# Turning early blocks of A with VectorE and ScalarE instead of TensorE, and taking the row sums out of sweep 5

### Which function is being tuned?

```python
def norm(v): return (v - mean(v)) / sqrt(var(v) + 1e-5)        # over the 64 columns
e = concat(p_u * (diag_u * x[:2048] @ W_u), p_i * (diag_i * x[2048:] @ W_i)) + x
x1 = norm(x + norm(A @ (A.T @ e)) * gamma + beta + x)
y = x1
for W, b in ((W0, b0), (W1, b1), (W2, b2)):
    y = ((A * A) @ y) @ W.T + b
x2 = norm(x1 + y)
x3 = norm(x2 + 1 - 0.1 * x2 - 0.01 * sum(x2 * (A @ x2), axis=1))
deg = sum(A, axis=1) + 1
out = norm(x3 + concat(x3, (A @ x3) / deg) @ W3.T)
```

### Which lines change?

- EARLY has three rows of A instead of two (27 turned blocks, not 19; 73 natural, not 81). They are not transposed on TensorE. VectorE's transpose works within squares of 32 x 32: for half of a block (DIRECT = 2 of 4 partition groups of the result) it transposes and moves at once with eight instructions, for the other half one instruction transposes in place order into `squares_sb`, and ScalarE's eight copies move the squares to their partitions.
- VectorE's row sums in sweep 0 go. The last column of x2 is replaced by ones in the operand of sweep 5 (x2's own last column is kept apart), so that this column of A @ x2 holds the row sums. The rows of x2 add up to nothing, so the last term of the dot product of x2 and A @ x2 is the product of the two sums over the other 63 columns; the projection of sweep 5 with unit + others adds it in. The degrees are made chunk by chunk in sweep 5's finish.
- x isn't loaded: it comes out of the first dense products with a unit matrix, from its transpose; ScalarE copies it out. The weights are centred up front.
- The NEXT steps of three rows get a bank each (the two of `transposed` are free now) and only the last column's are held back.

```diff
-EARLY = {0: range(0, NC), 1: range(1, NC)}
+EARLY = {0: range(0, NC), 1: range(1, NC), 2: range(2, NC)}
+Q = 32
+DIRECT = 2
+W_USER, W_CENTRE, W_ITEM, W_L1_2, W_SELF, W_NEIGH, W_L1_0, W_L1_1, W_UNIT = range(9)
+W_DEGREE = W_USER
+N_CENTRED = 6
+LAST = D - 1
-PROJECT = {0: W_UNIT, 1: W_UNIT, 5: W_UNIT, 2: W_L1_0, 3: W_L1_1, 4: W_L1_2, 6: W_NEIGH}
+PROJECT = {0: W_UNIT, 1: W_UNIT, 5: W_DEGREE, 2: W_L1_0, 3: W_L1_1, 4: W_L1_2, 6: W_NEIGH}
-HELD_COLUMNS = 2
+HELD_COLUMNS = 1
...
-        natural = [j for j in (E_ORDER if i == 0 else range(NC)) if j not in rows]
-        starts = {1 + 4 * q: r for q, r in enumerate(rows)}
-        turning = []
+        natural = [j for j in ([5, 1, 6, 2, 7, 3, 8, 4, 9] if i == 0 else range(NC)) if j not in rows]
+        loaded_at = {1 + 2 * q if i == 0 else 2 * q: r for q, r in enumerate(rows)}
+        used_at = {min(3 + 2 * q, len(natural) - 1) + (i == 0) * 3: r for q, r in enumerate(rows)}
+        number = {}
         for at, j in enumerate(natural):
-            if at in starts:
-                r = starts[at]
+            if at in loaded_at:
+                r = loaded_at[at]
                 early[r, i] = load(1, r, i)
-                turns.append(dict(I=r, J=i, buf=early[r, i], steps=[]))
-                turning += [(at, len(turns) - 1, 0), (at + 1, len(turns) - 1, 1), (at + 2, len(turns) - 1, 2)]
-            while turning and turning[0][0] <= at:
-                _, t, what = turning.pop(0)
-                r = turns[t]["I"]
-                if what < 2:
-                    turns[t]["steps"].append(len(steps))
-                    add(0, i, i, r, TURN, "slot", turns[t]["buf"], t, what)
-                else:
-                    add(0, i, i, r, THIS, "turned", turn=t)
+                turns.append(early[r, i])
+                number[r] = len(turns) - 1
             add(0, i, i, j, THIS, "slot", load(0, i, j))
+            if at in used_at:
+                r = used_at[at]
+                add(0, i, i, r, THIS, "turned", turn=number[r])
             if at >= 3 and waiting and i < NC - HELD_COLUMNS:
                 add(0, **waiting.pop(0))
-        assert not turning
...
+        squares_sb = partial[:, 2 * TC:2 * TC + 2, :].rearrange("p a b -> p (a b)").rearrange(
+            "p (q r s u) -> p q r s u", q=TC, r=TC, s=P // Q - DIRECT)
+        def quarter(block, s):
+            return block.rearrange("p a (b s u) -> p a b s u", b=TC, u=Q)[:, :, :, s, :]
...
+        def next_bank(n):
+            m = next_number[n]
+            return (acc_next + tr)[m] if m < len(EARLY) else acc_next[m % 2]
...
+            for g, c in enumerate(E_ORDER):
+                act.wait_ge(dense_done, g + 1)
+                x_at = 0 if c * TC >= USERS // P else 1
+                nc.scalar.copy(feat[X_BUF][:, c * TC:(c + 1) * TC, :], dense_banks[g][:, :, x_at, :]).then_inc(x_copied, 1)
+            act.dma_start(w_sb[:, W_DEGREE, :], weights[:, 9, :]).then_inc(degree_loaded, 16)
             for t in range(len(turns)):
+                act.wait_ge(turn_in_place_done, t + 1)
                 if t >= 2:
                     act.wait_ge(steps_done, turned_use[t - 2] + 1)
-                for r in range(TC):
-                    if r % 2 == 0:
-                        act.wait_ge(turn_row_done, t * TC // 2 + r // 2 + 1)
-                    else:
-                        act.wait_ge(steps_done, turns[t]["steps"][r // 2] + 1)
-                    tile = turns[t]["I"] * TC + r
-                    nc.scalar.activation(turned_sb[t % 2][:, r, :], tr[r % 2][:], ACT.Copy,
-                                         accum_out=rowsum[:, turns[t]["J"], tile:tile + 1]).then_inc(turn_row_copied, 1)
+                for s in range(DIRECT, P // Q):
+                    for c in range(P // Q):
+                        last = nc.scalar.copy(
+                            quarter(turned_sb[t % 2], c)[s * Q:(s + 1) * Q].rearrange("p r q v -> p q r v"),
+                            squares_sb[c * Q:(c + 1) * Q, :, :, s - DIRECT, :])
+                last.then_inc(turn_moved, 1)
...
-            pe.wait_ge(weights_loaded, 32)
-            for q in range(HALF):
-                if q in (0, HALF // 2):
-                    pe.wait_ge(xT_loaded[0 if q == 0 else 1], 16)
-                for h in range(2):
-                    t = h * HALF + q
-                    g = 2 * (q // 8) + h
-                    w = W_USER if t < USERS // P else W_ITEM
-                    part = slice(h * D, h * D + D)
-                    last = nc.tensor.matmul(dense_banks[g][:, q % 8 * D:q % 8 * D + D], xT_sb[part, q * P:(q + 1) * P],
-                                            w_sb[part, w, :], start=True, stop=True)
-                    if t == E_GROUPS[g][-1]:
-                        last.then_inc(dense_done, 1)
+            pe.wait_ge(weights_centred, 1)
+            for g in range(NC // 2):
+                if g in (0, 1, 3):
+                    pe.wait_ge(xT_loaded[(g + 1) // 2], 16)
+                if g >= 3:
+                    pe.wait_ge(e_ready, 2 * (g - 3) + 2)
+                for q in range(TC):
+                    for h in range(2):
+                        part = slice(h * D, h * D + D)
+                        first = W_USER if (h * NC // 2 + g) * TC < USERS // P else W_CENTRE
+                        last = nc.tensor.matmul(dense_banks[2 * g + h][:, q, :, :], xT_sb[part, (g * TC + q) * P:(g * TC + q + 1) * P],
+                                                w_sb[part, first:first + 2, :].rearrange("p w d -> p (w d)"), start=True, stop=True)
+                        if q == TC - 1:
+                            last.then_inc(dense_done, 1)
...
                 if st["source"] == "turned":
-                    pe.wait_ge(turn_row_copied, (st["turn"] + 1) * TC)
+                    pe.wait_ge(turn_direct_done, st["turn"] + 1)
+                    pe.wait_ge(turn_moved, st["turn"] + 1)
...
-                if part == TURN:
-                    for r in (2 * st["half"], 2 * st["half"] + 1):
-                        row = st["turn"] * TC + r
-                        if row >= 2:
-                            pe.wait_ge(turn_row_copied, row - 1)
-                        for q in range(TC):
-                            last = nc.tensor.transpose(tr[r % 2][:, q * P:(q + 1) * P], a[:, q, r * P:(r + 1) * P], eye_sb[:])
-                        if r % 2 == 0:
-                            last.then_inc(turn_row_done, 1)
...
+                if degrees is not None:
+                    row_sums, dst = degrees
+                    link(V.tensor_scalar(dst, row_sums, 1.0, None, ALU.add))
+                    link(V.reciprocal(dst, dst))
...
-            def sum_rows(st):
-                b = bufs[st["buf"]]
+            def turn(t):
+                b = bufs[turns[t]]
+                block = slot_sb[b["slot"]]
                 dve.wait_ge(slot_loaded[b["slot"]], 16 * b["loads"])
-                V.tensor_reduce(rowsum[:, st["I"], st["J"] * TC:(st["J"] + 1) * TC], slot_sb[b["slot"]][:], AX.X, ALU.add).then_inc(rowsums_done, 1)
+                if t >= 1:
+                    dve.wait_ge(turn_moved, t)
+                V.transpose(squares_sb, block.rearrange("p q (r s u) -> p q r s u", r=TC, u=Q)[:, :, :, DIRECT:, :]).then_inc(turn_in_place_done, 1)
+                if t >= 2:
+                    dve.wait_ge(steps_done, turned_use[t - 2] + 1)
+                for s in range(DIRECT):
+                    for c in range(P // Q):
+                        last = V.transpose(quarter(turned_sb[t % 2], c)[s * Q:(s + 1) * Q].rearrange("p r q v -> p q r v"),
+                                           quarter(block, s)[c * Q:(c + 1) * Q])
+                last.then_inc(turn_direct_done, 1)
...
                 if s == 5:
                     x2 = feat[RESIDUAL[s]][:, rows, :]
-                    link(V.tensor_scalar(h2[:], x2, 0.9, 1.0, ALU.mult, ALU.add))
+                    link(V.tensor_scalar(h2[:, :, 0:LAST], x2[:, :, 0:LAST], 0.9, 1.0, ALU.mult, ALU.add))
+                    link(V.tensor_scalar(h2[:, :, LAST], x2_last[:, rows], 0.9, 1.0, ALU.mult, ALU.add))
                 dve.wait_ge(projected, n + 1)
                 if s == 0:
                     last = V.tensor_copy(dst, src)
                 elif s == 1:
-                    centre(src)
+                    link(V.tensor_copy(h1[:], src))
+                    spread()
                     link(normed(h0[:]))
                     link(V.tensor_tensor(h0[:], h0[:], vec4(V_GAMMA), ALU.mult))
                     link(V.tensor_tensor(h0[:], h0[:], vec4(V_BETA), ALU.add))
...
                     link(V.tensor_tensor(h1[:], src, h0[:], ALU.add))
                     spread(meanwhile)
-                    last = normed(dst)
+                    link(V.scalar_tensor_tensor(x2_last[:, rows], h1[:, :, LAST], float(D) ** 0.5, r4[:], ALU.mult, ALU.mult))
+                    last = V.scalar_tensor_tensor(dst[:, :, 0:LAST], h1[:, :, 0:LAST], float(D) ** 0.5,
```

(173 more changed lines are left out.)

11 lines of the change are left out of this document (4 added, 7 removed).

### Where does the old version spend its time?

How to read it: one execution, slowest core, us unless ns; L and a number is a source line. 1 busy time by engine, 2 the same in 40 slices (tenths; PEclk the granted TensorE clock), 3 DMA queues, 4 the chain that set the end, 5 groups by cost and what they waited for, 6 DMA issues and landing times.

```text
span 1331.7 us, 15342 instructions
## 1 busy us (share of the span) xinstructions
PE 1312.5 (99%) x6512; PEld 516.9 (39%) x6512; DVE 451.8 (34%) x669; ACT 449.6 (34%) x373; POOL 50.7 (4%) x55
## 2 busy tenths in 40 slices
PE   7999999999999999999999999999999999999997
PEld 4343444433333333444334444333333444433332
DVE  6777667754222232110011010132111533211323
ACT  1121211212344489655566564045573000000000
POOL 0000000011000000000000000000000000000001
PEclk9999999999999999999999999999999999999999
DMA  9999999999999999998799995899749999979996
GB/s 380 421 421 421 421 421 422 421 420 421 421 421 422 420 406 422 334 324 312 256 377 351 318 325 191 310 422 360 257 160 389 421 392 314 321 252 368 421 420 252
DMA packets 72323, 483.60 MB, mean 363 GB/s; under 512 B 12992, under 2 KB 13248, under 8 KB 13760
## 3 DMA queue, kind: packets, MB, share of 16 engines
q1 hardware_dynamic: 66400, 481.06, 91.9%
q10 hardware_dynamic: 5856, 1.56, 0.5%
HBM read 481.29 MB, written 1.31 MB: 362 GB/s over the span
## 4 chain that ended last, share of the span: by engine, by line
PE 91%; DMA 6%; issue 1%; SPq 1%; DVE 0%; POOLq 0%; POOL 0%; DVEq 0%
PE acc L532 42%; PE acc_next L521 26%; PE acc_next L532 18%; DMA slot<-in_A_natural 4%; DMA slot<-in_A_transposed 2%; PE nat L547 2%; PE transposed L506 2%; SPq L399 1%; PE transposed L570 0%; PE transposed L559 0%; POOLq L284 0%; SPq L386 0%; POOL row_rstd L455 0%; SPq L384 0%; SPq L382 0%
## 5 line engine op out<-in xcount | busy, mean ns | idle before, releaser
L532 PE MATMUL acc<-slot,features 128*64 128x512 f32 x2720 | 625.2, 596 | 5.1 <-DMA slot<-in_A_natural 5.1
L432 ACT ACTIVATE slot<-slot 128x2048 f32<-128x2048 f32 x210 | 394.4, 1905 | 353.7 <-PE acc L532 139.9
L521 PE MATMUL acc_next<-slot,features 128*128 128x512 f32 x792 | 346.2, 595 | 0.0
L532 PEld LDWEIGHTS acc<-slot,features 128*64 128x64 f32 x2720 | 186.2, 137 | 356.4 <-issue 346.5
L532 PE MATMUL acc_next<-slot,features 128*64 128x512 f32 x1144 | 266.2, 593 | 0.0
L521 PEld LDWEIGHTS acc_next<-slot,features 128*128 128x128 f32 x792 | 148.5, 190 | 186.2 <-issue 181.6
L627 DVE TENSOR_TENSOR acc_sb<-acc,partial 128x512 f32<-128x512 f32 x47 | 32.5, 691 | 457.3 <-issue 201.2
L653 DVE TENSOR_REDUCE rowsums_then_x3T<-slot 128x4 f32<-128x2048 f32 x81 | 180.4, 2280 | 7.1 <-DMA slot<-in_A_natural 6.4
L532 PEld LDWEIGHTS acc_next<-slot,features 128*64 128x64 f32 x1144 | 80.6, 137 | 157.8 <-issue 155.0
L420 ACT ACTIVATE partial<-transposed 128x512 f32<-128x512 f32 x76 | 44.7, 594 | 210.1 <-PE transposed L506 210.1
L455 POOL TENSOR_TENSOR row_rstd<-row_square_sum,minus_half 128x4 f32<-128x4 f32 x50 | 50.4, 1008 | 1277.6 <-DVE row_square_sum L599 1277.6
(11 more groups left out here) (58 smaller groups left out, 214.1 us busy)
## 6 DMA issues: line engine op xcount, KB each, us to landing
slot<-in_A_transposed SPq DMA_DIRECT2D x375, 1024.0 KB, 10.3
slot<-in_A_natural SPq DMA_DIRECT2D x81, 1024.0 KB, 27.2
partial<-in_xT SPq DMA_DIRECT2D x2, 640.0 KB, 5.5
out<-features ACTq DMA_DIRECT2D x10, 128.0 KB, 17.5
slot<-in_x SPq DMA_DIRECT2D x1, 1024.0 KB, 8.0
weights_sb<-in_weights SPq DMA_DIRECT2D x2, 128.0 KB, 2.9
slot<-in_x SPq DMA_DIRECT2D x1, 256.0 KB, 8.2
vectors_sb<-in_vecs ACTq DMA_DIRECT2D x1, 160.0 KB, 5.0
```

The costliest lines, as they stand in the source:

```text
L432: nc.scalar.activation(slot_sb[bufs[dst]["slot"]][:], source[:], ACT.Square).then_inc(squares_done, 1)
L521: last = nc.tensor.matmul(bank[:], feats[:, st["J"] * TC + q, low:low + 2, :].rearrange("p b d -> p (b d)"), a[:, q, :], start=NEXT in fir ...
L532: last = nc.tensor.matmul(bank[half, :], x_op[:, st["J"] * TC + q, :], a[:, q, :], start=part in first and q < 2, stop=ends_here and q >= 2)
```

### How long did it take before?

| | |
|---|---|
| time, median of 3 (lowest to highest) | 1333.66 us (1333.37 to 1333.82) |
| profiled execution | 1333.62 us, span 1331.7 us |
| TensorE busy | 1312.5 us, 99% |
| VectorE / ScalarE busy | 451.8 us, 34% / 449.6 us, 34% |
| chain that ended last | PE 91%, DMA 6%, issue 1% |
| blocks loaded | 81 natural, 375 transposed, 1 MB each |

### Faster or slower?

The edit saved 0.99% of the run time.

| | before | after |
|---|---|---|
| time, median of 4 | 1333.68 us | 1320.57 us |
| ratio, 95% interval | | 0.9901 (0.9889 to 0.9913) |
| span of the profiled execution | 1331.7 us | 1317.6 us |
| TensorE busy | 1312.5 us | 1272.6 us |
| TensorE not busy (span less busy) | 19.2 us | 45.0 us |

The kernel is 13.1 us faster (1.0%). TensorE lost 39.9 us of work, and 25.8 us of that came back as idle time.

The account below looks back on a forecast made before the run. It took the DMA stream and TensorE as nearly equal limits in sweep 0, and TensorE alone behind it. An earlier end of sweep 0 (10 us) plus products done ahead (15 us) gave 25 us off: 1309 us, range 1299 to 1325.

Parts of the forecast that it names:

- The stream is the floor of sweep 0: Sweep 0: it needs a hundred 1,048,576-byte blocks at 421 GB/s, 249 us of DMA, which the change doesn't shorten.
- Sweep 0 ends near 260, where the old kernel ended it near 270: End of sweep 0: comes 10 us earlier once the transposes leave TensorE.
- 3 were said for x: Stream of sweep 0: no longer loading x (1.3 MB) shortens it by 3 us.
- the 5 that were allowed: End of sweep 0: the last block lands near 255 us and the sweep ends near 260.
- 258 us of work and 12 us of waits: Old kernel's sweep 0 on TensorE: transposes, 113 products and small ones, plus waits, ending near 270 us.
- price of a product, 1.84 us: TensorE: a product is 8 matmuls of 0.23 us (625.2 / 2720), 1.84 us.
- 21 instead of 13 products, 15 us: TensorE's slack in sweep 0: 21 instead of 13 products of sweep 1 fit before its end, 15 us off.
- The remaining 16 us of the 41.5 turn into waits for the DMA: TensorE: 16 of the 41.5 us of removed transposes become waits for the DMA instead of gain.
- A turn takes "about 6 us" of VectorE: VectorE: half in place 1.2 us, eight transposes about 0.6 us each; about 6 us a turn, 162 in all.
- The way to the other side: VectorE transposes f32 at half rate, 12 us a turn, setting sweep 0: about 1384 us; slower by over 0.2% had chance 0.12.
- VectorE's and ScalarE's turning fits into 25 us a column: Sweep 0: VectorE's turns and ScalarE's eight copies of about 0.6 us each both fit into 25 us a column.
- the added work of sweep 5 hides and the tail stays: Sweep 5: its added operations hide under the lags, and the tail stays as it was.

### Why was the prediction right, and which terms were off?

It forecast 1309 us (1299 to 1325), faster; 1320.57 us was measured. The direction and the mechanism held, the size was twice too large: 25 us forecast, 13.1 measured (14.1 by the spans of the traces). Of the 10.9 us between forecast and traces 7.4 are the end of sweep 0 and 3.5 the products done ahead.

**The main cause.** Sweep 0 can't end before its hundred 1 MB blocks have landed, and the old kernel's TensorE already ended it 3.2 us behind the last of them. So the 41.5 us of transposes taken off TensorE there come back as time only in two ways: sweep 0 ends 2.6 us earlier (its last block lands 3.9 us earlier, as less is loaded ahead of it, and 1.3 us more of TensorE's work stand behind it), and eight more products of sweep 1 are done in the idle time (21 instead of 13), 1.72 us each, 13.8 us in all, of which a new wait behind sweep 0 takes 1.9 us. Six of the eight come with the third early row. With everything of the change kept but two early rows instead of three, the kernel took 1332.45 us (ratio to before 0.9992, 0.9982 to 1.0001); 8.1 us of the difference to the full change lie behind sweep 0, where the six products are missing, and 4.7 us are a hold-up of that kernel's own in the last column.

**The stream is the floor of sweep 0: right.** With 10 of the 100 loads left out (25 us of stream) the kernel after got 14.9 us faster, 1305.64 us; the kernel before, with the same cut, only 3.2 us (1330.32 us). The old kernel stood at both limits (its TensorE waited for nothing from 70.2 to 258.1 us and then for a block), the new one at the stream alone.

**"Sweep 0 ends near 260, where the old kernel ended it near 270", 10 us off: wrong, this is the failed term.** The ends were 263.9 and 266.5 us, 2.6 us apart. Both were misplaced. The new one was put 3.9 us too early, because the block that lands at 258.3 us in the old kernel was taken for the last of the sweep. Two more follow it at the stream's pace, and the last lands at 263.3 us. The stream did end earlier, by 3.9 us where 3 were said for x, but from there (no run puts x's load back alone): the last block lands at 259.4 us and not near 255, and the 4.5 us of TensorE's work behind it are near the 5 that were allowed. The old end was put 3.5 us too late. It was counted as 258 us of work and 12 us of waits; the waits were 12.1 us (7.0 and 5.1), so the work was 266.5 - 12.1 = 254.4 us. So the old kernel ended sweep 0 8 us behind the block of 258.3 us and only 3.2 us behind the last block, and there was no backlog of 10 us to win.

The count had two errors that partly cancelled, which is luck. Its price of a product, 1.84 us, came from 625.2 us over 2720 matmuls, but busy time holds the tail of each run of matmuls as well: eight are shown as 1.89 to 1.94 us long, while the next product starts 1.72 us after them. Over 113 products that is 13.6 us too much; since the sum was only 3.6 us too high, about 10 us of other work were missing in it, and which is not worked out here. The Trainium skill's page TensorE: Matmul & The Clock Gate ("Wait — 56ns, not 53.3ns?") gives 215.7 ns from start to start for 512 columns at 2.4 GHz; the trace agrees (1.72 us / 8 = 0.215).

**"21 instead of 13 products, 15 us": right in the count,** 13.8 us by the measured product. Of these a new wait took back 1.9 us: the third row's chunk in sweep 1 has three products left, too few to cover VectorE's finish of row 0 (275.67 to 283.80 us), and TensorE stood until 284.57.

**"The remaining 16 us of the 41.5 turn into waits for the DMA": right in kind, too small.** TensorE's idle time went from 19.2 to 45.0 us, 25.8 more. A part of it carries another name in the waits: 17.8 us on VectorE's copies of the sums, 10.2 us of it in one piece at 42 to 52 us, where two turns stood ahead of a copy. It cost nothing here: with all turning left out the kernel took 1320.85 us, those waits became waits for blocks, and sweep 0 ended at 264.0 us instead of 263.9. With ten loads left out (1305.64 us) 13.4 us of such waits remained and TensorE waited for no block after 37 us, so there they were no longer covered by the stream.

**A turn takes "about 6 us" of VectorE, and it fits: right.** It took 6.8 us (1.25 and eight times 0.70). The way to the other side, a transpose at half the rate, didn't come: 1024 elements take 1.245 us and 512 take 0.697, so 1.07 ns for each element more, where a row sum takes 2.280 us for 2048 (1.11 ns) and a copy of 512 takes 0.692 us. The Trainium skill says in the Vector Engine (DVE) Microarchitecture Reference (3.8, The reshape front-end and per-opcode configuration) that the transpose is pipelined to one element per cycle per lane; the trace agrees in that transposing 512 elements takes as long as copying them (0.697 and 0.692 us).

**That VectorE's and ScalarE's turning fits into 25 us a column: only just.** It fits by its sum, three turns of 6.8 us, but not always by its order. With two early rows a turn did hold up the copy of the ninth column: 2.9 us of wait at 248 us and then 24 matmuls in 7.00 us at the lower clock, so that sweep 0 ended at 268.6 us. There the hold-up came too late to be made good.

**That the added work of sweep 5 hides and the tail stays: no sign of a cost.** Behind sweep 0 the account closes within 0.4 us (13.8 - 1.9 = 11.9 us against 11.5 us). No run put the row sums alone back, so what taking them off VectorE is worth is not shown.

### What carries over to other kernels?

Where two limits lie close, work taken off one of them mostly makes holes: ask what can be moved into the holes, and count the gain by that. Look for the last place where the engine waits for the stream, and for when the stream's last block lands, which need not be the block that the chain shows. Waits of any name before that place were made good here, as long as the stream was the limit; only what is done before it and what is left behind it counted. The price of a unit of work is taken from the starts of units in a row, since a group's busy time divided by its count can be 7% too high (1.84 against 1.72 us); and the end of a stage is read from the timeline where there is one, since a sum of prices can be near it by luck.

### What did the runs show of the hardware?

A VectorE transpose from 32 partitions to 32 others took as long as an operation on as many elements of each of 128 partitions: 512 elements on 32 partitions 0.697 us, where a copy of 512 on 128 partitions took 0.692 us and a transpose of 1024 on 128 partitions 1.245 us. Moving squares across partitions therefore cost four and a half times as much for the same data: the half of the block that moves takes eight instructions and 5.6 us, the half in place one of 1.25 us.

Around holes in TensorE's work the granted clock fell to 1.2 GHz, half of full. In the kernel after, the first large hole (41.8 to 52.0 us) is almost all at half (0.50):

```profile
40.00:42.00 2.00, 1.83 (x8) 0.71 1.03 430
...
44.00:50.00 6.00, 0.00 (x0) 0.50 1.03 425
50.00:54.00 4.00, 1.97 (x20) 0.50 1.00 416
...
57.00:59.00 2.00, 2.00 (x10) 0.78 1.01 422
```

The clock had begun to fall before the hole, during 8 matmuls that followed a wait of 2.6 us, and came back while TensorE was working. In a sweep that waits for its stream this was free; in the last column of the kernel with two rows it cost 1.7 us (7.00 - 5.32).
